# Two of eight output tiles formed as (k times x) times c in place of k times (x times c)

**Profiler page.** One profiled execution on the slowest core, in us unless ns is written; L12 is line 12 of the kernel. 1 busy time (PEld: TensorE's weight loads), 2 busy tenths in 40 slices (PEclk: granted clock), 3 DMA queues, 4 the chain that ended last, 5 costly groups with the idle time before them and its releaser, 6 DMA issues.

```text
span 101.4 us, 1985 instructions; the slowest of 8 cores (100.1 to 101.4 us)
## 1 busy us (share of the span) xinstructions
PE 95.3 (94%) x666; PEld 77.5 (76%) x666; DVE 43.5 (43%) x98; ACT 42.5 (42%) x80; POOL 14.9 (15%) x43
## 2 busy tenths in 40 slices
PE   5999999999999999999999999999999999999910
PEld 5978888888888988888888898888888855856800
DVE  1063799045544981037300168223650067506470
ACT  2542253688766202227222430222742242855750
POOL 3000002000001409100000002800000003713720
PEclk9999999999999999999999999999999999999995
DMA  0598999698946400110020000020001300234263
GB/s 4 174 254 271 332 321 300 229 290 252 350 149 244 183 0 0 40 65 6 2 85 19 0 6 0 2 80 23 0 0 29 82 0 0 98 112 157 95 240 135
DMA packets 7930, 11.74 MB, mean 116 GB/s; under 512 B 1904, under 2 KB 2672, under 8 KB 7920
## 3 DMA queue, kind: packets, MB, share of 16 engines
q1 hardware_dynamic: 7488, 11.23, 35.1%
q10 hardware_dynamic: 432, 0.39, 1.2%
HBM read 9.50 MB, written 2.11 MB: 115 GB/s over the span
## 4 chain that ended last, share of the span: by engine, by line
PE 94%; DVE 1%; POOLq 1%; issue 1%; DVEq 0%
PE ring L462 22%; PE ring L380 22%; PE ring L363 11%; PE ring L399 9%; PE gram L514 8%; PE gram L380 5%; PE gram L374 4%; PE aux L380 3%; PE spare_bank L380 3%; PE ring L428 3%; PE ring L487 1%; PE gram L487 1%; PE gram L370 1%; PE gram L475 1%; PE aux L487 1%; PE aux L502 1%
## 5 line engine op out<-in xcount | busy, mean ns | idle before, releaser
L561 ACT ACTIVATE zT<-ring 128x512 f32<-128x512 f32 x12 | 7.2, 598 | 17.7 <-PE ring L380 15.5
L462 PE MATMUL ring<-w_hi,hT_hi 128*128 128x512 f32 (+1 forms) x36 | 13.4, 372 | 0.0
L462 PE MATMUL ring<-w_lo,hT_hi 128*128 128x512 f32 (+1 forms) x36 | 13.2, 366 | 0.0
L462 PE MATMUL ring<-w_hi,hT_lo 128*128 128x512 f32 (+1 forms) x36 | 13.2, 365 | 0.0
L380 PE MATMUL ring<-hT_hi,w_hi 128*128 128x512 f32 x32 | 12.6, 392 | 0.0
L725 DVE TENSOR_TENSOR w_lo<-stage,w_hi 128x512 fp32r<-128x512 f32 x16 | 10.7, 704 | 4.3 <-ACT w_hi L553 4.3
L380 PE MATMUL ring<-hT_hi,w_lo 128*128 128x512 f32 x32 | 12.5, 389 | 0.0
L380 PE MATMUL ring<-hT_lo,w_hi 128*128 128x512 f32 x32 | 12.5, 389 | 0.0
L462 PEld LDWEIGHTS ring<-w_hi,hT_hi 128*128 128x128 f32 x36 | 6.8, 188 | 2.7 <-issue 1.6
L721 DVE TENSOR_TENSOR w_lo<-ring,w_hi 128x512 fp32r<-128x512 f32 x4 | 2.8, 692 | 14.1 <-ACT w_hi L561 14.1
L561 ACT ACTIVATE stage<-ring 128x512 f32<-128x512 f32 (+1 forms) x8 | 4.5, 568 | 8.7 <-PE ring L462 8.7
(11 more groups left out here) (132 smaller groups left out, 160.8 us busy)
## 6 DMA issues: line engine op xcount, KB each, us to landing
stage<-x SPq DMA_DIRECT2D x2, 1024.0 KB, 10.2
stage<-xT SPq DMA_DIRECT2D x7, 256.0 KB, 9.6
out<-stage SPq DMA_DIRECT2D x7, 256.0 KB, 2.3
stage<-wT_grav SPq DMA_DIRECT2D x4, 256.0 KB, 8.8
stage<-w_v SPq DMA_DIRECT2D x4, 256.0 KB, 5.4
stage<-wT_o SPq DMA_DIRECT2D x4, 256.0 KB, 7.8
stage<-wT_lang SPq DMA_DIRECT2D x3, 256.0 KB, 8.3
spread<-cols_dram SPq DMA_DIRECT2D x4, 128.0 KB, 2.8
```

The lines of the kernel that those rows point to most:

```text
L462: last = pe.matmul(bank(name), a[g][:, c, tile], b[:, c, cols_], start=(c == 0 and n == 0), stop=(c == DC - 1 and n == 2))
L561: act.activation(dst, bank(name), ACT.Copy).then_inc(hi_written, 1)
```

**Timings so far.**

| | before |
|---|---|
| time, median of 3 runs | 102.8 us (102.65 to 102.99) |
| span of the profiled execution, slowest of 8 cores | 101.4 us (cores 100.1 to 101.4) |
| mean granted TensorE clock, cores | 0.986 to 0.999 |
| busy: TensorE matmul / VectorE / ScalarE / GpSimd | 95.3 / 43.5 / 42.5 / 14.9 us |
| last matmul record ends, from the start of the span | 96.65 us |

**Task.**

```python
z_l = x @ W_lang.T;  z_g = x @ W_grav.T;  v = x @ W_V.T
zn  = z_l / max(norm(z_l), 1e-8)
A_l = max(zn @ zn.T, 0) * not_eye
d2  = max(|z_g|^2 + |z_g|^2.T - 2 * z_g @ z_g.T, 0)
A_g = exp(-d2 / (2 * sigma**2)) * not_eye
K_l, K_g = A * adj / max(rowsum(A * adj), 1e-8)   # for each A
K   = w_l * K_l + (1 - w_l) * K_g                 # w_l = sigmoid(gate_logit)
out = layernorm(x + (K @ v) @ W_O.T)              # over the 512 features
```

**Modification.** Group 1's tiles 0 and 3 no longer go through v. Right after the outputs of group 0, a new step on TensorE forms u = (k times x) transposed for both tiles in two ring banks, one for each graph of a tile: 32 chunks of 64 columns in all, half of them in each bank. ScalarE copies u to its high part and VectorE subtracts that to get the low part. The output bank is then filled by 12 matmuls of u with c (two times 12 of 256 columns for the two halves of tile 3) that add onto the seed. Tile 1 now has its v formed where tile 0 had it, and tiles 1 and 2 form the pair that goes through v. Jobs, banks and the order of seeds and normalisations move with it. The host swaps the middle graphs of four from tile 1 on, where it did so from tile 0 on, for the pair.

```diff
--- before.py
+++ after.py
@@ -26,22 +26,23 @@
     LATE = GROUPS * TILES - 2
     HALVES = (slice(0, HALF), slice(HALF, D))
     BATCHES = ((0, 1), (1, 1), (2, 2), (4, 1), (5, 1), (6, 1))
-    LAST_PIECES = (slice(0, P), slice(P, HALF))
     RING = 4
     assert P == 2 * N and ROWS == D == 512 and GROUPS == 2 and DC == TILES
 
     order = [("z", g, w, j) for g in range(GROUPS) for w in (LANG, GRAV) for j in range(DC)]
     order += [("c", i) for i in range(DC)]
-    order += [("v", 0, 0), ("v", 0, 1), ("v", 0, 2), ("v", 0, 3), ("v", 1, 0),
-              ("out", 0, 0), ("out", 0, 1), ("out", 0, 2), ("out", 0, 3), ("v", 1, 1), ("v", 1, 2),
-              ("out", 1, 0), ("out", 1, 1), ("out", 1, 2), ("v", 1, 3, 0), ("v", 1, 3, 1), ("out", 1, 3, 0),
-              ("out", 1, 3, 1)]
+    order += [("v", 0, 0), ("v", 0, 1), ("v", 0, 2), ("v", 0, 3), ("v", 1, 1),
+              ("out", 0, 0), ("out", 0, 1), ("out", 0, 2), ("out", 0, 3), ("u", 0), ("u", 1), ("v", 1, 2),
+              ("out", 1, 0), ("out", 1, 1), ("out", 1, 2), ("out", 1, 3, 0), ("out", 1, 3, 1)]
     LAST = (1, TILES - 1)
+    U_TILES = (0, TILES - 1)
+    seed_order = [("out", 0, 0), ("out", 0, 1), ("out", 0, 2), ("out", 0, 3), ("out", 1, 1), ("out", 1, 0),
+                  ("out", 1, 2), ("out", 1, 3, 0), ("out", 1, 3, 1)]
     JOB = {name: i for i, name in enumerate(order)}
     HI_COUNT = {name: i + 1 for i, name in enumerate([n for n in order if n[0] != "out"])}
     split_jobs = [n for n in order if n[0] == "c"]
     LO_COUNT = {name: i + 1 for i, name in enumerate(split_jobs)}
-    SEED_COUNT = {name: i + 1 for i, name in enumerate([n for n in order if n[0] == "out"])}
+    SEED_COUNT = {name: i + 1 for i, name in enumerate(seed_order)}
 
     x_rows = x.rearrange("(g t a) n d -> g t (a n) d", t=TILES, a=2)
     out_rows = out.rearrange("(g t a) n d -> g t (a n) d", t=TILES, a=2)
@@ -65,15 +66,12 @@
                 ("z", 0, GRAV, 2): gram_banks[0], ("z", 0, GRAV, 3): gram_banks[1],
                 ("out", 0, 0): gram_banks[0], ("out", 0, 1): spare_bank[:, :],
                 ("out", 0, 2): aux[:, :], ("out", 0, 3): gram_banks[1],
-                ("out", 1, 0): ring[3][:, :], ("out", 1, 1): ring[0][:, :], ("out", 1, 2): gram_banks[0],
-                ("out", 1, 3, 0): spare_bank[:, 0:HALF], ("out", 1, 3, 1): aux[:, 0:HALF]}
-        ring_jobs = [name for name in order if name not in BANK and name[:3] != ("v", *LAST)]
+                ("out", 1, 0): ring[1][:, :], ("out", 1, 1): ring[0][:, :], ("out", 1, 2): gram_banks[0],
+                ("out", 1, 3, 0): ring[2][:, 0:HALF], ("out", 1, 3, 1): spare_bank[:, 0:HALF]}
+        ring_jobs = [name for name in order if name not in BANK]
         for i, name in enumerate(ring_jobs):
             BANK[name] = ring[i % RING][:, :]
         BEFORE_IN_BANK = dict(zip(ring_jobs[RING:], ring_jobs))
-        for half, name in enumerate((("v", 1, 1), ("v", 1, 2))):
-            BANK["v", *LAST, half] = BANK[name][:, 0:HALF]
-            BEFORE_IN_BANK["v", *LAST, half] = name
 
         stage = [sb(f"stage{i}", [P, DC, D]) for i in range(4)]
         W_SLOT, XT_SLOT, ROWS_SLOT = (0, 2, 0, 1), (1, 3), (2, 3)
@@ -118,7 +116,8 @@
         factor_spread = sb("factor_spread", [P, N, TILES, 2])
         kT_own = [sb(f"kT_own{g}", [P, TILES, N]) for g in range(GROUPS)]
         v_full = [stage[0], stage[1]]
-        last_v = v_full[LAST[0]][:, LAST[1], HALVES[1]]
+        uT_hi = sb("uT_hi", [P, len(U_TILES), DC, 2, N], F32R)
+        uT_lo = sb("uT_lo", [P, len(U_TILES), DC, 2, N], F32R)
 
         spread_by_tile = spread[:, :, :, :].rearrange("p m t w -> p t w m")
 
@@ -452,28 +452,45 @@
 
             def v_job(name):
 
-                _, g, t = name[:3]
-                tile, cols_ = slice(t * P, (t + 1) * P), columns_of(name)
+                _, g, t = name
+                tile = slice(t * P, (t + 1) * P)
                 take(name)
                 for c in range(DC):
                     if JOB[name] == JOB["v", 0, 0]:
                         pe.wait_ge(lo_written, LO_COUNT["c", c])
                     for n, (a, b) in enumerate(((hT_hi, c_hi), (hT_hi, c_lo), (hT_lo, c_hi))):
-                        last = pe.matmul(bank(name), a[g][:, c, tile], b[:, c, cols_],
+                        last = pe.matmul(bank(name), a[g][:, c, tile], b[:, c, :],
                                          start=(c == 0 and n == 0), stop=(c == DC - 1 and n == 2))
                 last.then_inc(ring_filled, 1)
 
-            def out_job(name):
-
-                _, g, t = name[:3]
+            def u_job():
+
+                g = GROUPS - 1
+                for a in range(2):
+                    take(("u", a))
+                pe.wait_ge(kT_ready, g + 1)
+                pe.wait_ge(rows_loaded[g], 16)
+                for i, t in enumerate(U_TILES):
+                    for c in range(DC):
+                        for a in range(2):
+                            rows_a = slice(a * N, (a + 1) * N)
+                            at = (i * DC + c) * N
+                            last = pe.matmul(bank(("u", a))[:, at:at + N], rows[g][rows_a, t, c * P:(c + 1) * P],
+                                             kT_own[g][rows_a, t, :], start=(i == 0 and c == 0), stop=False,
+                                             skip_group_check=True)
+                            if i == len(U_TILES) - 1 and c == DC - 1:
+                                last.then_inc(ring_filled, 1)
+
+            def u_out_job(name):
+
                 cols_ = columns_of(name)
-                pe.wait_ge(kT_ready, g + 1)
+                i = U_TILES.index(name[2])
                 pe.wait_ge(seeded, SEED_COUNT[name])
-                pe.wait_ge(hi_written, HI_COUNT[("v",) + name[1:]])
-                for a in range(2):
-                    rows_a = slice(a * N, (a + 1) * N)
-                    last = pe.matmul(bank(name)[rows_a, :], kT_own[g][rows_a, t, :], v_full[g][rows_a, t, cols_],
-                                     start=False, stop=True, skip_group_check=True)
+                pe.wait_ge(u_lo_ready, 2)
+                for c in range(DC):
+                    for n, (a, b) in enumerate(((uT_hi, c_hi), (uT_hi, c_lo), (uT_lo, c_hi))):
+                        last = pe.matmul(bank(name), a[:, i, c, :, :].rearrange("p a n -> p (a n)"), b[:, c, cols_],
+                                         start=False, stop=(c == DC - 1 and n == 2), skip_group_check=True)
                 last.then_inc(ring_filled, 1)
 
             def out_pair(g, t):
@@ -488,20 +505,6 @@
                                          kT_own[g][rows_half, t + side, :], v_full[g][rows_half, t + side, :],
                                          start=False, stop=True, skip_group_check=True)
                     last.then_inc(ring_filled, 1)
-
-            def last_out_job():
-
-                name = ("out", *LAST, 1)
-                g, t = LAST
-                pe.wait_ge(kT_ready, g + 1)
-                pe.wait_ge(seeded, SEED_COUNT[name])
-                for i, piece in enumerate(LAST_PIECES):
-                    pe.wait_ge(hi_written, HI_COUNT["v", *LAST, 1] + i)
-                    for a in range(2):
-                        rows_a = slice(a * N, (a + 1) * N)
-                        last = pe.matmul(bank(name)[rows_a, piece], kT_own[g][rows_a, t, :], last_v[rows_a, piece],
-                                         start=False, stop=True, skip_group_check=True)
-                last.then_inc(ring_filled, 1)
 
             def grams(g):
 
@@ -532,17 +535,15 @@
                 c_job(i)
             for t in range(TILES):
                 v_job(("v", 0, t))
-            v_job(("v", 1, 0))
+            v_job(("v", 1, 1))
             out_pair(0, 0)
             out_pair(0, 2)
-            v_job(("v", 1, 1))
+            u_job()
             v_job(("v", 1, 2))
-            out_pair(1, 0)
-            out_job(("out", 1, 2))
-            v_job(("v", 1, 3, 0))
-            v_job(("v", 1, 3, 1))
-            out_job(("out", 1, 3, 0))
-            last_out_job()
+            u_out_job(("out", 1, 0))
+            out_pair(1, 1)
+            for half in range(2):
+                u_out_job(("out", *LAST, half))
 
         @block.scalar
         def _(act):
@@ -567,13 +568,12 @@
                 hi(("c", i), c_hi[:, i, :])
 
             def v_part(name):
-                hi(name, v_full[name[1]][:, name[2], columns_of(name)])
-
-            def last_v_pieces():
-                name = ("v", *LAST, 1)
-                act.wait_ge(ring_filled, JOB[name] + 1)
-                for piece in LAST_PIECES:
-                    act.activation(last_v[:, piece], bank(name)[:, piece], ACT.Copy).then_inc(hi_written, 1)
+                hi(name, v_full[name[1]][:, name[2], :])
+
+            def u_part(a):
+                act.wait_ge(ring_filled, JOB["u", 1] + 1)
+                act.activation(uT_hi[:, :, :, a, :].rearrange("p i c n -> p (i c) n"),
```

(41 more changed lines are left out.)

**After the run.** The edit hardly moved the run time (+0.32%).

| | before | after |
|---|---|---|
| time, median of 8 runs | 102.97 us | 103.28 us |
| median / mean of the seven runs under 104 us | 102.97 / 102.90 us | 103.18 / 103.25 us |
| ratio, 95% interval | | 1.0032 (1.0017 to 1.0048) |
| span of the profiled execution, slowest core | 101.4 us (cores 100.1 to 101.4) | 101.6 us (cores 100.3 to 101.6) |
| busy: TensorE matmul / VectorE / ScalarE / GpSimd | 95.3 / 43.5 / 42.5 / 14.9 us | 94.7 / 44.4 / 42.2 / 14.6 us |

The profiled execution after took 103.15 us. The change made the kernel slower, by 0.31 us in the medians of all eight runs and by 0.21 to 0.35 us in the medians and means of the seven.

A forecast was written before the change was run, and what follows sets the result against it. TensorE was taken to bound the kernel where the change acts, followed by a fixed tail. 102.8 us minus a net 0.8 (2.09 removed, 1.3 added for u) plus 0.1 of waiting gave 102.1 us, range 101.4 to 102.8.

The forecast's parts named there:

- What is removed: On the chain that ended last: outputs of tile (1, 2), 0.90 us, and the last tile's halves, 0.58 and 0.61, together 2.09 us.
- What u costs: On TensorE: 16 f32 matmuls of 64 columns, 32 records; 1.0 us at gram pace, 2.0 if weight load paces; estimate 1.3 us.
- As many split matmuls as before: On TensorE: each removed v becomes twelve matmuls of u with c; the last two halves take the same 3.07 us.
- A wait of 0.1 us at the first product with u: TensorE after v of tile 2: subtractions end near 88.4 us, ScalarE's seed near 88.7; 0.1 us of waiting allowed.
- The tail has the same parts: After the last matmul: tail parts unchanged, because tile 2's scales finish on GpSimd before the last statistics.
- The strongest way to a slower kernel: u at weight-load pace, 2.0 us, then TensorE stands about 0.7 us for low part and seed: 103.4 us; chance of slower 0.09.

**Why the prediction was wrong.**

The prediction was 102.1 us, a gain of 0.7; measured was a loss of 0.31 us (ratio 1.0032, 1.0017 to 1.0048). The main cause in two parts: forming u, the product of k and x, cost TensorE 1.93 us, nearly all of the 2.09 us that the removed products had taken; and two of those products had stood between tile (1, 2), the last but one, and the last tile, so that the last stores now queue behind that of tile (1, 2) and the tail from the last matmul to the end is 0.30 us longer (5.09 us instead of 4.79, mean of 8 cores). Of the 1.0 us between forecast and result, u makes up 0.6 us and the tail 0.3 us; the other terms and the rest that no row explains come to 0.1 us.

- **What is removed (right).** 2.09 us of output products (0.90, 0.58 and 0.61 us) left the chain that ended last, as forecast.
- **What u costs (mis-sized, the larger part of the miss).** The estimate was 1.3 us, between 1.0 us by the gram matmuls and 2.0 us if the load of the wider weights sets the pace. It measured 1.93 us, 60 ns for each of 32 records. With 64 of the 128 weight columns, which leaves half of u out, TensorE's stretch from the outputs of group 0 to its last matmul fell by 0.94 us to 10.80 us on three of four cores at full clock, and the time was 1.0 us under the kernel before. So the upper bound was the price, not a point in between. The Trainium skill, "TensorE: Matmul & The Clock Gate", section "LDWEIGHTS (loading the stationary operand)", says that the load's time follows the number of columns and not the depth. The traces agree: matmuls with 128x64 weights (the grams) and with 64x64 ones came about 30 ns apart, those with 64x128 ones 60.
- **As many split matmuls as before (right but for 0.1 us).** The two products of 512 columns took 5.75 us instead of 5.66, and the halves 3.04 instead of 3.07. TensorE's stretch went from 11.84 to 11.74 us, within 0.01 us on every core: the forecast gain of 0.8 was 0.1.
- **A wait of 0.1 us at the first product with u (wrong, harmless).** There was none: low parts and seed were ready at 88.80 and 89.06 us, about 0.4 us later than forecast, and TensorE came to the product at 89.46, since u had taken 0.6 us longer. With the narrow weights, where TensorE came earlier, the twelve products took 2.87 us on three cores and 3.03 on the fourth instead of 2.80, so the allowance had the right size for a short u.
- **The tail has the same parts (the step that failed in its mechanism, and turned a small gain into a loss).** It held because tile (1, 2)'s scales finish on GpSimd before the last statistics. They did before (at 96.18 us, the last statistics at 97.18), but not after (97.26 against 97.01 us). Tile (1, 2) now leaves TensorE 3.04 us ahead of the last matmul instead of 4.25 (93.45 of 96.49 us, before 92.40 of 96.65), and the first of the three tiles at 92.43 us instead of 91.50, while GpSimd takes about 1.05 us for each in turn. The compute behind the last matmul did keep its length, 2.30 us to the issue of the last store. What the step left out was the store of tile (1, 2): ScalarE finished that tile at 98.14 us instead of 97.35, so its 256 KB were issued 0.6 us ahead of the last tile's instead of 1.5, and the DMA engines, nearly idle before the last tile until then, were full. From the last issue to the last packet it took 2.05 us instead of 1.75. With only that normalisation held back in the kernel before, the time rose by 0.36 us on one chip and 0.48 on another, and the tail to 5.11 and 5.04 us. With that store left out, the tails were equal, 4.87 and 4.91 us in the changed kernel and 4.89 in the one before, and the changed kernel's time was 0.12 us under the kernel before on one chip and 0.01 over on the other.
- **The strongest way to a slower kernel.** It was named as u at 2.0 us plus a wait of 0.7 us on TensorE. Its first half came true; the wait did not, and the stores took its place.

The sum of the profiles is 0.30 - 0.10 = 0.2 us, within the interval of the measured 0.31 us (0.18 to 0.49). That the rest is chance between executions is likely but was not shown. The work ahead of the changed part doesn't explain it: in the two profiles the outputs of group 0 end 0.19 us later after the change (84.33 against 84.14 us, mean of 8 cores), but in the other runs of both kernels they end at 84.28 to 84.39 us.

The Trainium skill, "DMA: Bandwidth & Descriptors", section "Queues, rings and completion order", says that each DMA engine takes turns between the queues it has work for. By that rule ScalarE's half of the last tile need not wait for the whole store of tile (1, 2), which is on SyncE's queue. The traces agree in part. In the kernel before with tile (1, 2) held back, and on one core of the changed kernel, packets of both queues run side by side: on that core ScalarE's begin at 99.26 us, and the last of tile (1, 2) ends at 100.35. On the slowest core of the changed kernel ScalarE's begin at 99.99 us, when next to nothing of tile (1, 2) is left, 1.25 us from their issue instead of 0.95. Either way the last data come later.

**What to carry to other kernels.**

Price small matmuls by the width of their weights: with 64 moving columns it set the pace here (60 ns at 128 weight columns, 29 to 31 ns at 64), and rows of the same moving width but narrower weights give only the lower bound. When work is cut between the last-but-one and the last output of a kernel, follow the last-but-one through statistics, scales and store: it needs to be off the DMA engines before the last store starts. Work there covers that store, and to remove it can gain less than its time, here 0.3 us less.

**What was not expected of the hardware.**

A 256 KB store issued 0.6 us ahead of the last one cost 0.3 us, and the same store issued 1.5 us ahead cost nothing that could be seen. With the queues free some 0.8 to 1.0 us pass from the issue to the first data, and 256 KB then take about 0.75 us at 350 GB/s. An estimate from these figures is that two such stores collide when they are issued less than about 0.75 us apart, although each takes 2 us or more to landing; only 0.43, 0.59 and 1.53 us were measured. In the kernel before, the matmuls of v ran 0.227 us apart, and those of u with c in the changed kernel 0.233; the reason wasn't looked for.
